# Column quarters, a new order of the row-maxima products, and the turn of the maxima as quarter products

## The diff under test

Four edits: (1) in the last three pairs of groups the chunks of the group with fewer keys come earlier; (2) the quota is 208/43 maxima a step up to step 56 and 4 from there, where it was 4.9 up to step 72 and 4 from there, and the steps of the projection move along; (3) two key loads, the output weight and its bias are issued behind `max_row` of groups 2 and 3, where they stood ahead of it; (4) the turn of the maxima, a transpose with 48 output rows, becomes two products with 32 and 16 output rows, and the copy reads float32.

```diff
--- before.py
+++ after.py
@@ -181,8 +181,9 @@
 
             def chunk_order(n):
 
-                order = [(g, c) for g in (2 * n, 2 * n + 1) for c in range(groups[g][0] + 1)]
-                return sorted(order, key=lambda e: (e[1], e[0])) if n > NHQ else order
+
+                first, second = ([(g, c) for c in range(groups[g][0] + 1)] for g in (2 * n, 2 * n + 1))
+                return first[:2] + second[:1] + first[2:] + second[1:] if n > NHQ else first + second
 
             chunks = [(g, i, c) for n in range(NG_A // 2) for g, c in chunk_order(n) for i in range(SUB)]
             EARLY = 2
@@ -196,7 +197,7 @@
 
                 if d < 14:
                     return (0, 0, 0, 0, 2, 5, 8, 12, 16, 22, 29, 36, 42, 48)[d]
-                return 48 + (d - 13) * 49 // 10 if d < 72 else 336 + (d - 72) * 4
+                return 48 + (d - 13) * 208 // 43 if d < 56 else 256 + (d - 56) * 4
 
             def max_steps():
 
@@ -274,8 +275,8 @@
             LAST_ROWS = {(4, 3): (0, 1), (5, 2): (2, 3)}
 
 
-            WEIGHT_STEP, TURN_STEP = 138, 154
-            HEADS_STEP, SUM_STEP = {140: 0, 147: 1}, {144: 0, 150: 1}
+            WEIGHT_STEP, TURN_STEP = 141, 155
+            HEADS_STEP, SUM_STEP = {142: 0, 148: 1}, {146: 0, 151: 1}
             HEADS_SLOT = {0: 2, 3: 3}
             LAST_OF = [max(g for g, (qt, _) in enumerate(groups) if qt == b) for b in range(NB)]
 
@@ -515,14 +516,16 @@
                         outs_landed(NB - 1)
                         constant_rows(4)
                         constant_rows(5)
-                        load_keys(4)
-                        load_keys(5)
-                        sp.dma_start(raw_o[:, :, :], Wo.rearrange("(hh p) c -> p hh c", p=P)).then_inc(s["loaded_o"], 16)
-                        sp.dma_start(bias_o[:, :], bo.rearrange("(o c) -> o c", o=1).broadcast_to([P, H])).then_inc(s["loaded_o"], 16)
                         for d in range(1, NS):
                             for g in turned(d):
                                 if g >= EARLY:
                                     max_row(g)
+                            if d == turn_at[EARLY]:
+                                load_keys(4)
+                                load_keys(5)
+                            if d == turn_at[EARLY + 1]:
+                                sp.dma_start(raw_o[:, :, :], Wo.rearrange("(hh p) c -> p hh c", p=P)).then_inc(s["loaded_o"], 16)
+                                sp.dma_start(bias_o[:, :], bo.rearrange("(o c) -> o c", o=1).broadcast_to([P, H])).then_inc(s["loaded_o"], 16)
                             for g in range(QSLOTS, NG_A):
                                 if queries_free(g) == d:
                                     sp.wait_ge(s["weighted"], d)
@@ -791,9 +794,12 @@
                             pe.wait_ge(s["max_parts"], g + 1)
                             if turn_use[g]:
                                 pe.wait_ge(s["x_free"], turn_use[g])
-                            nc.tensor.transpose(psum[0:NHQ * NPART * SUB, turn_bank(g), 0:HALF].bitcast(BF16),
-                                                max_parts[:, g % 2].rearrange("p a b c -> p (a b c)"), identb[:, :]
-                                                ).then_inc(s["x_full"], 1)
+                            parts_of = max_parts[:, g % 2].rearrange("p a b c -> p (a b c)")
+                            for r in range(0, NHQ * NPART * SUB, 32):
+                                end = min(r + 32, NHQ * NPART * SUB)
+                                last = nc.tensor.matmul(psum[r:end, turn_bank(g), 0:P], parts_of[:, r:end], identb[:, :], start=True, stop=True,
+                                                        skip_group_check=True)
+                            last.then_inc(s["x_full"], 1)
 
                         def early_step(u):
 
@@ -1131,7 +1137,7 @@
                             act.wait_ge(s["x_full"], turn_use[g] + 1)
                             if g >= 2:
                                 act.wait_ge(s[f"max_in{(g - 2) % 4}"], 16 * ((g - 2) // 4 + 1))
-                            nc.scalar.activation(max_rows[:, g % 2, :], psum[0:NHQ * NPART * SUB, turn_bank(g), 0:HALF].bitcast(BF16), ACT.Copy
+                            nc.scalar.activation(max_rows[:, g % 2, :], psum[0:NHQ * NPART * SUB, turn_bank(g), 0:P], ACT.Copy
                                                  ).then_inc(s["x_free"], 1)
                             act.wait_ge(s["x_free"], turn_use[g] + 1)
                             act.sem_inc(s["max_rows"], 1)
```

## The program it belongs to

```python
scores = jnp.einsum('bqhd,bkhd->bhqk', q, k) * scale
scores = jnp.where(causal, scores, jnp.finfo(scores.dtype).min)
attn = jax.nn.softmax(scores, axis=-1)
o = jnp.einsum('bhqk,bkhd->bqhd', attn, v).reshape(B, S, H)
return o @ Wo.T + bo
...
inter = gelu * up
out = jnp.einsum('tn,hn->th', inter, Wd)
...
x = x + 0.5 * ffn(layernorm(x))
x = x + attention(layernorm(x))
x = x + 0.5 * ffn(layernorm(x))
```

## Where the time went without the edit

| what | value |
|---|---|
| time, median of 3 runs | 1080.78 us (1078.87 to 1081.66) |
| profiled execution | 1082.53 us, span 1080.8 us |
| busy in the span: TensorE, VectorE, ScalarE, GpSimd | 1033.5, 690.5, 562.8, 96.0 us |
| chain of waits, by engine | TensorE 74%, VectorE 16%, ScalarE 2%, DMA 2% |
| exp L1201 | 258.3 us busy, 548 instructions, 535 ns |
| maxima L1408 (whole rows), L1411 (masked) | 234.9 us, 680 ns; 114.4 us, 487 ns |
| copies of attention outputs L1128 | first at 398.3, last at 796.4 us |

### Its profile

The page is one execution under the profiler, slowest core; times in us unless marked ns, Lnnn a source line. Parts: engine busy times, 40 slices in busy tenths (PEclk is TensorE's granted clock), DMA queues, the critical chain, the costliest instruction groups (busy, mean ns, idle before and its releaser), DMA issues.

```text
span 1080.8 us, 24222 instructions
## 1 busy us (share of the span) xinstructions
PE 1033.5 (96%) x9936; PEld 703.2 (65%) x9936; DVE 690.5 (64%) x1593; ACT 562.8 (52%) x1030; POOL 96.0 (9%) x337
## 2 busy tenths in 40 slices
PE   6999999999999889899999999999999999999998
PEld 4888888887876433333334444443468888888887
DVE  7986545446567479899998989984435334343333
ACT  6763443442444646666667787777753324233232
POOL 0000000000001035332101202111010000000000
PEclk9999999999999889999999999999999999999999
DMA  7010040042041651222013012010000000000000
GB/s 202 2 33 3 11 127 1 10 147 51 21 115 38 172 125 37 52 71 56 3 36 75 18 41 57 16 29 3 2 1 1 1 20 1 2 20 1 20 1 20
DMA packets 85184, 44.23 MB, mean 41 GB/s; under 512 B 47954, under 2 KB 85074, under 8 KB 85074
## 3 DMA queue, kind: packets, MB, share of 16 engines
q1 hardware_dynamic: 85074, 42.69, 15.0%
HBM read 25.63 MB, written 16.78 MB: 39 GB/s over the span
## 4 chain that ended last, share of the span: by engine, by line
PE 74%; DVE 16%; ACT 2%; issue 2%; DMA 2%; SPq 1%; POOL 1%; ACTq 0%; DVEq 0%; POOLq 0%
PE psum L897 17%; PE psum L665 15%; DVE attn_part_max L1408 12%; PE psum L914 8%; PE psum L680 8%; PE psum L759 7%; PE psum L828 6%; PE psum L786 6%; PE psum L712 2%; PE psum L123 1%; PE psum L873 1%; PE psum L724 1%; ACT attn_prob L1206 1%; DVE attn_junk L1411 1%; DMA qk_rows<-qkv_parts 1%
## 5 line engine op out<-in xcount | busy, mean ns | idle before, releaser
L1201 ACT ACTIVATE attn_prob<-psum 128x512 f32<-128x512 f32 (+3 forms) x548 | 258.3, 535 | 121.5 <-PE psum L759 118.9
L1408 DVE TENSOR_REDUCE attn_part_max<-psum 128x1 f32<-128x512 f32 x384 | 234.9, 680 | 5.3 <-PE psum L782 2.3
L665 PE MATMUL psum<-ffn_xt,all_w_hi 128*128 128x512 f32 x512 | 167.1, 408 | 0.0
L828 PE MATMUL psum<-attn_prob,attn_vals 128*32 128x512 f32 (+3 forms) x1280 | 146.6, 533 | 2.9 <-POOL attn_prob L584 2.4
L1411 DVE CUSTOM_DVE_ANT_0 attn_junk<-psum,attn_mask 128x128 bf16<-128x128 f32 (+3 forms) x256 | 114.4, 487 | 38.0 <-PE psum L786 29.3
L1514 DVE TENSOR_TENSOR ffn_act_out<-ffn_act_out,psum 128x512 f32<-128x512 f32 x64 | 44.0, 687 | 111.9 <-ACT ffn_act_out L1242 111.7
L1242 ACT ACTIVATE ffn_act_out<-psum 128x512 f32<-128x512 f32 x64 | 38.2, 597 | 130.1 <-PE psum L897 130.1
L665 PEld LDWEIGHTS psum<-ffn_xt,all_w_hi 128*128 128x128 f32 x512 | 92.2, 191 | 17.5 <-issue 0.3
L680 PE MATMUL psum<-all_w_hi,ffn_inner 128*128 128x256 f32 x512 | 102.8, 285 | 0.1
L665 PE MATMUL psum<-ffn_xt,all_w_lo 128*128 128x512 f32 x256 | 101.8, 398 | 0.0
L914 PE MATMUL psum<-all_w_hi,ffn_inner 128*128 128x256 f32 x512 | 100.3, 280 | 0.1
(11 more groups left out here) (154 smaller groups left out, 1659.9 us busy)
## 6 DMA issues: line engine op xcount, KB each, us to landing
qk_rows<-qkv_parts SPq DMA_DIRECT2D x16, 384.0 KB, 2.5
qk_rows<-qkv_parts SPq DMA_DIRECT2D x16, 256.0 KB, 3.0
attn_q_early<-qk_rows SPq DMA_DIRECT2D x8, 384.0 KB, 4.3
attn_k_early<-qk_rows SPq DMA_DIRECT2D x8, 384.0 KB, 4.7
attn_vals<-v_rows SPq DMA_DIRECT2D x48, 64.0 KB, 3.6
attn_k<-qk_rows SPq DMA_DIRECT2D x8, 384.0 KB, 3.6
attn_q<-qk_rows SPq DMA_DIRECT2D x8, 384.0 KB, 3.5
attn_k_late<-qk_rows SPq DMA_DIRECT2D x8, 384.0 KB, 3.5
```

What stands on the lines that cost most here:

```text
L665: last = nc.tensor.matmul(psum[:, 2 * m + q % 2, :], w_part[a][:, 3 * g + m, pl, o:o + P], xt[:, b % 2, c, pl, :], start=(n == 0), stop=(n ...
L828: last = nc.tensor.matmul(psum[32 * hd:32 * hd + 32, O0, at:BT], vals[:, r % KSLOTS * SUB + kb % SUB, VALUES_AT[hd]:VALUES_AT[hd] + 32], p ...
L1201: nc.scalar.activation(prob[:, n % PRING, at:BT], psum[:, score_bank(n), at:BT], ACT.Exp).then_inc(s["exp"], 1)
L1408: nc.vector.tensor_reduce(to, psum[:, bank, :], AX.X, ALU.max).then_inc(s["max_read"], 1)
```

## Measured

Faster: a run takes 1.0% less time than it did.

The kernel after takes 1069.76 us, the median of 4 runs (1069.43 to 1071.34); the kernel before took 1081.22 us in the same runs. The ratio is 0.9899 with a 95% interval of 0.9879 to 0.9919, about 11 us less.

What follows compares the result with a forecast made beforehand. VectorE's reductions were taken to set the steps with 4.9 maxima, TensorE more those with 4. The terms -7.7 - 1.3 + 2 + 0.5 - 3.5 = -10 took 1080.8 to 1070.8 us, range 1065.5 to 1076.5.

Steps and rivals of the forecast that it cites:

- Fewer maxima in the steps that VectorE sets: Steps 56 to 72 go from 4.9 to 4 maxima, from 3.02 to 2.54 us a step: 7.7 us gained.
- The price in the steps behind 136: Four steps behind 136 now carry maxima, costing 2 us; projection steps packed closer may cost some 0.5 us.
- The loads behind the maxima's DMA: Early loads queued ahead of the maxima's DMA; TensorE waited 4.0 us in two places; issuing them later gives 3.5 us back.
- Steps 14 to 56: These steps have 1.3% fewer maxima, about 1.3 us less.
- The turn as quarter products: The turn of the maxima becomes 16 small instructions: nothing measurable.
- The order of the chunks: New chunk order lets group 10 still end its maxima in step 72, so no deadline is missed; no size given.

## Review

### Why the prediction was right

The time was forecast at 1070.8 us and measured at 1069.76 us; the signs and places of the main terms were right as well, though one of them came out right by a working that was not.

**Fewer maxima in the steps that VectorE sets, the main cause.** The prediction took the steps with 4.9 maxima as set by VectorE at 3.02 us and those with 4 at 2.54 us, and expected 7.7 us from taking the 16 steps 56 to 72 from 4.9 maxima to 4. With the new pace and order alone the kernel took 1075.07 us against 1081.94 us (ratio 0.9939, 0.9924 to 0.9955), and its trace gained 7.9 us between steps 48 and 76. The new order alone took 81.8 us for these steps, as before (81.7 us), so the gain is that of the pace. That VectorE and not TensorE sets these steps, though the profile shows TensorE busy 10.00 of 10 us at 550 us, is shown by a kernel whose reductions read half a row, with all products kept: it took 1056.29 us, and steps 16 to 76 fell from 176.6 to 160.3 us. The steps with 4 maxima, which the prediction called limited more by TensorE, gained less there, 5.4 of 142.5 us, but not nothing: VectorE has a share in them too. The work was not removed: VectorE is busy 690.3 us in the whole kernel against 690.5 us. It was moved, 8.3 us of it out of steps 48 to 76, to where VectorE had time: steps 132 to 144 hold 10.0 us more of its work and take only 1.6 us longer.

**The price in the steps behind 136.** Forecast: 2.5 us for four more steps with maxima and the packed projection. Measured: steps 132 to 160 take 69.4 us in place of 66.8 us, 2.6 us more, of which 1.6 us are in steps 132 to 144 and 1.0 us behind them.

**The loads behind the maxima's DMA.** Forecast: 3.5 us back of the 4.0 us that TensorE waited in two places for rows of maxima. With the loads issued later and nothing else changed the kernel took 1077.87 us against 1081.94 us, ratio 0.9955 (0.9940 to 0.9971), that is 0.0045 x 1081.9 = 4.9 us, within 3.1 to 6.5 us. So the size was right within the noise, but the working was not, and that it came out is in part luck. Only the first wait, 2.5 us for the rows of group 2, stood behind the loads, and it is gone; the second, 1.5 us for those of group 3, was not behind them and stayed (1.6 us). What the prediction left out was the clock: behind the first wait TensorE worked at a granted clock of 0.50, 1.2 GHz in place of 2.4, from 394 to 398 us. About 2 us lost by that is an estimate, 4 us of work at half rate; no run takes it alone. The Trainium skill's page "TensorE: Matmul & The Clock Gate", section "HAM oscillation — how this bites in real kernels", describes a wait for a DMA after which TensorE starts slow. The traces of the kernels before and after agree (0.50 right after the wait, and 1.00 throughout from 380 to 402 us where the wait is gone), but in the profiled execution with the loads later and nothing else changed the clock fell to 0.61 and 0.53 from 392 to 396 us without that wait.

**Steps 14 to 56.** Forecast: 1.3 us. In the trace of the new pace and order alone, steps 28 to 48 gained 0.6 us, as in the kernel after, and no more can be told: stretches of half clock of 2 to 4 us near 435 us come and go from one trace to the next and hide it.

**The turn as quarter products.** Forecast: nothing measurable. With the turn alone changed the kernel took 1080.98 us (ratio 0.9995, 0.9984 to 1.0005), and with every edit but the turn 1071.46 us against 1081.87 us (0.9898, as the whole change with 0.9899). The new turn takes away fourteen gaps of 0.32 us, which the profile shows on TensorE's weight loads and not on its matmuls. They show nowhere in the time: with and without them steps 48 to 132 take 216.0 us. Why not stays open.

**The order of the chunks.** The prediction gave it as what lets group 10 end its maxima by step 72 at the slower pace. That is right by the program, but the order is no harmless helper: alone, at the pace of before, it made the kernel slower, 1091.28 us (ratio 1.0087, 1.0055 to 1.0119), with two stretches of 16 steps that are longer by 4.2 and 4.1 us. The pace alone doesn't go either: with the old order group 10's maxima would be turned in step 78, behind its first step, 76, by the program. The order and the pace only work together.

Taken together, 7.9 us and 0.6 us from traces, 2.6 us the other way and 4.9 us from the run times make 10.8 us; the whole change measured 0.0101 x 1081.2 = 10.9 us.

### What to carry to other kernels

Where an engine shares a pipeline with others, compare the time of a step in stretches with different amounts of its work: the difference (3.02 against 2.54 us here) is an estimate of what moving work out gives back, and a busy time of 10.00 of 10 us on TensorE doesn't show who sets the step. Even out work by finding a stretch in which the limiting engine idles (here 10.0 us of VectorE's work cost 1.6 us), and look for the deadlines on both sides: the order that lets the work come later may also ask for its inputs earlier. On a queue that issues in order, a small DMA that TensorE will wait for goes ahead of bulk loads that are needed later. Sort the waits by what stands ahead of each DMA before they are priced, since only those behind the loads can go, and allow for the half clock that may follow one.

### What the runs showed of the hardware that was not expected

A wait of TensorE's matmuls of about 2 us (2.0 and 1.8 us) was followed by stretches of a granted clock of 0.50, in the kernel before at 394 to 398 us and in the kernel with the new order alone at 634 to 636 us. With the loads issued later and nothing else changed the clock fell at 392 to 396 us too (0.61 and 0.53), with no wait for those rows ahead of it, so the wait isn't all that decides. Whether it falls differs between executions: in the traces of this study there were such stretches near 354, 375 and 435 us in some kernels and not in others whose program is the same up to there. The six runs of the kernel with the later loads alone spread over 7.8 us (1074.43 to 1082.27 us), with mean clocks of 0.997 in the shortest and 0.991 in the longest. The kernel after spread over 1.9 us, at a mean clock of 0.995 in all four runs.

A whole-row maximum over 512 float32 columns in PSUM took 678 ns and one over 256 took 424 ns, so half the columns saves 254 ns. By an estimate, a straight line through these two widths, some 170 ns don't depend on the width.
